# Key loads ahead of block stores, four rescale slots, seven open key groups at the feed-forward head, and one staging buffer for each piece of Wq and Wk

## The edit

Five things are done.

1. SyncE's queue: within a group's last chunk the next K load is issued first, then T, two block stores, the V load, and the other two stores. A finished block is written in place in its quarter of `o_sb` (the `x1o` tiles are gone), and VectorE waits for its store before it starts that quarter anew in the next group.
2. The rescale factors `s_al` and `s_lp` have four slots in place of two, and ScalarE waits for the accumulation of item i-4, not i-2.
3. The first unit's statistics, normalisation and first two transposes and mixes of the feed-forward part stand inside the last items of the attention.
4. The first unit's keys: seven PSUM banks are open at once, and the loop over the column chunks is outermost; transposes of chunk k+2 stand between. All feed-forward banks move by one.
5. Wq and Wk: 16 staging tiles, all 16 loads issued at once by SyncE; small constants are loaded behind them, three bias tiles by ScalarE. The first eviction of A stands ahead of the split of the bias sums.

```diff
-    s_al = const("s_al", [128, 2])
-    s_lp = const("s_lp", [128, 2])
+    s_al = const("s_al", [128, 4])
+    s_lp = const("s_lp", [128, 4])
...
+    stq = [at(f"stq{i}", 96 + 4 * i, [128, 1024]) for i in range(16)]
...
-        for p in range(32):
-            kk, side = p // 2, p % 2
-            if p >= 4:
+        for p in range(16):
+            e.dma_start(out=stq[p].ap(), in_=rows(W_NAMES[p % 2], p // 2)
+                        ).then_inc(q_ld[p], 16)
+        for dst, src in ((c_idb, idbd), (c_onb, onbd), (c_idf, idfd),
+                         (c_mask, maskd), (c_mur, murf), (c_muk, mukf),
+                         (c_eps, epsd), (bob, bobd)):
+            e.dma_start(out=dst.ap(), in_=src.ap()).then_inc(c_ld, 16)
+        for p in range(16, 32):
+            if p >= 20:
                 e.wait_ge(w_h, p - 3)
...
+        def store_x1(t):
+            s = epi_blk[t] % 4
+            e.wait_ge(gp_x1, t + 1)
+            e.dma_start(out=x1d.ap()[epi_blk[t]],
+                        in_=o_sb.ap()[:, s * 1024:(s + 1) * 1024]
+                        ).then_inc(x1_st[s], 16)
+            if t + 2 < NBLK:
+                e.dma_start(out=xb[t % 2].ap(), in_=xr3[epi_blk[t + 2]]
+                            ).then_inc(xb_ld[t % 2], 16)
...
-            if j == g:
-                for t in range(4 * g, 4 * g + 4):
-                    e.wait_ge(gp_x1, t + 1)
-                    e.dma_start(out=x1d.ap()[epi_blk[t]], in_=x1o[t % 3].ap()
-                                ).then_inc(x1_st[t % 3], 16)
-                    if t + 2 < NBLK:
-                        e.dma_start(out=xb[t % 2].ap(), in_=xr3[epi_blk[t + 2]]
-                                    ).then_inc(xb_ld[t % 2], 16)
             if n + 2 < NCK:
                 load_k(n + 2)
+            if j == g:
+                if g + 2 < NU:
+                    load_t(g + 2)
+                store_x1(4 * g)
+                store_x1(4 * g + 1)
+            if n + 2 < NCK:
                 load_v(n + 2)
-            if j == g and g + 2 < NU:
-                load_t(g + 2)
-            if n == NCK - 3:
+            if j == g:
+                store_x1(4 * g + 2)
+                store_x1(4 * g + 3)
+            if n == NCK - 4:
...
+        def keys(u, mo, k):
+
+            o = bank(c_u(u) + mo + 1)
+            wh = fw(f_w[0], k, 0, mo * 128, 128)
+            wl = fw(f_w[0], k, 1024, mo * 128, 128)
+            e.matmul(o, wh, hl(xk, k, 0, 0, 512), start=(k == 0), stop=False)
+            e.matmul(o, wh, hl(xk, k, 4096, 0, 512), start=False, stop=False)
+            mm = e.matmul(o, wl, hl(xk, k, 0, 0, 512), start=False,
+                          stop=(k == NCH - 1))
+            if k == NCH - 1:
+                mm.then_inc(pe_k, 1)
+
+        for i in range(NI + 2):
+            if i < NI:
+                scores(i)
+            if i == NI - 1:
+                transposes2(0, 0)
+            if 1 <= i <= NI:
+                weights_t(i - 1)
+            if i == NI:
+                transposes2(0, 1)
+            if i >= 2:
+                values(i - 2)
+
         for u in range(NU):
             if u == 0:
+
                 e.wait_ge(fw_ld[0], 16)
-            for mo in range(NCH):
-                g = c_u(u) + mo
-                bank_ready(g)
                 for k in range(NCH):
-                    if mo == 0:
-                        e.wait_ge(ac_kh, 8 * u + k + 1)
-                        e.wait_ge(gp_kl, 8 * u + k + 1)
-                    wh = fw(f_w[0], k, 0, mo * 128, 128)
-                    wl = fw(f_w[0], k, 1024, mo * 128, 128)
-                    e.matmul(bank(g), wh, hl(xk, k, 0, 0, 512),
-                             start=(k == 0), stop=False)
-                    e.matmul(bank(g), wh, hl(xk, k, 4096, 0, 512),
-                             start=False, stop=False)
-                    mm = e.matmul(bank(g), wl, hl(xk, k, 0, 0, 512),
-                                  start=False, stop=(k == NCH - 1))
-                mm.then_inc(pe_k, 1)
+                    e.wait_ge(ac_kh, k + 1)
+                    e.wait_ge(gp_kl, k + 1)
+                    for mo in range(7):
+                        if k == 0:
+                            bank_ready(c_u(0) + mo)
+                        keys(0, mo, k)
+                    if k + 2 < NCH:
+                        transposes2(0, k + 2)
+                bank_ready(c_u(0) + 7)
+                for k in range(NCH):
+                    keys(0, 7, k)
+            else:
+                for mo in range(NCH):
+                    bank_ready(c_u(u) + mo)
+                    for k in range(NCH):
+                        if mo == 0:
+                            e.wait_ge(ac_kh, 8 * u + k + 1)
+                            e.wait_ge(gp_kl, 8 * u + k + 1)
+                        keys(u, mo, k)
...
+        a_evict(0)
         split(acc_u.ap(), u_h.ap(), u_l.ap())
+        a_evict(1)
         e.scalar_tensor_tensor(s_cp.ap(), c_bq.ap(), 1.0, c_bk.ap(),
                                op0=OP.mult, op1=OP.mult,
                                accum_out=s_cc.ap())
@@ -788,7 +842,8 @@
         e.tensor_tensor(s_ccl.ap()[:, 0:1], s_cc.ap(), s_cch.ap()[:, 0:1],
                         op=OP.subtract)
         split(acc_c.ap(), ce_h.ap(), ce_l.ap())
-        for g in range(8):
+        pair(8)
+        for g in range(2, 8):
...
-            if i >= 1:
-                e.wait_ge(ac_p, i)
+            if i >= 2:
+                e.wait_ge(ac_p, i - 1)
...
+            if j == 0 and g > 0:
+                e.wait_ge(x1_st[s], 16 * g)
...
+                e.scalar_tensor_tensor(o, o, s_li.ap(), xb[t % 2].ap(),
+                                       op0=OP.mult, op1=OP.add
+                                       ).then_inc(dv_x1, 1)
...
+            if i == NI - 1:
+                mix(0, 0)
+            if i >= 2:
+                accumulate(i - 2)
+            if i == NI:
+                mix(0, 1)
+            if i == NI - 8:
+                ln2_stats(e)
+            if i == NI - 6:
+                ln2_norm(e, 0)
+
+
+        for c in range(2, NCH):
...
-                e.wait_ge(dv_o, i - 1)
                 e.wait_ge(gp_lo, i - 1)
                 e.wait_ge(pe_t, i - 1)
+            if i >= 4:
+                e.wait_ge(dv_o, i - 3)
```

More of the change, by code:

```diff
@@ L140, in build_core @@
     xb = [at(f"xb{i}", 130 + 4 * i, [128, 1024]) for i in range(2)]
-    x1o = [at(f"x1o{i}", 138 + 4 * i, [128, 1024]) for i in range(3)]
     f_w = [at("wk2", 0, [128, 16384], BF16), at("wr", 32, [128, 16384], BF16),
@@ L161, in build_core @@
     c_ld = sem("c_ld")
+    c_b = sem("c_b")
+    q_ld = [sem(f"q_ld{i}") for i in range(16)]
     w_ld = [sem(f"w_ld{i}") for i in range(4)]
@@ L198, in build_core @@
     gp_x1 = sem("gp_x1")
-    x1_st = [sem(f"x1_st{i}") for i in range(3)]
+    x1_st = [sem(f"x1_st{i}") for i in range(4)]
     fw_ld = [sem(f"fw_ld{i}") for i in range(3)]
@@ L276, in c_x @@
     def c_x(u, c):
-        return c if u == 0 else c_u(u - 1) + 16 + 2 * c
+        return 7 if u == 0 else c_u(u - 1) + 16 + 2 * c
     def c_v(u, i):
@@ L306, in sync_prog @@
             e.dma_start(out=stg[p % 4].ap(),
-                        in_=rows(W_NAMES[2 * (kk // 8) + side], kk % 8)
+                        in_=rows(W_NAMES[2 + p % 2], p // 2 - 8)
                         ).then_inc(w_ld[p % 4], 16)
@@ L409, in sync_prog @@
         e.dma_start(out=f_w[2].ap(), in_=wcd.ap()[2]).then_inc(fw_ld[2], 16)
-        for i in range(3):
-            e.wait_ge(x1_st[i], 16 * ((NBLK - i + 2) // 3))
+        for i in range(4):
+            e.wait_ge(x1_st[i], 16 * NU)
         load_x1r(e, 0)
@@ L430, in load_xin @@
         if u == 0:
-            for i in range(3):
-                e.wait_ge(x1_st[i], 32 if i == 0 else 16)
+            for i in range(4):
+                e.wait_ge(x1_st[i], 16)
         else:
@@ L497, in tensor_prog @@
         e.wait_ge(w_lg, 16)
-        e.wait_ge(c_ld, 16 * 11)
+        e.wait_ge(c_ld, 16 * 8)
         for i in range(16):
@@ L624, in values @@
             mm.then_inc(pe_pv, 1)
[L626 to L632, removed]
-        def bank_ready(g):
-            if g < 8:
-                if g < 2:
+        def bank_ready(g):
+            p = g - 8
+            if p < 0:
+                return
+            if p == 7:
+                e.wait_ge(dv_x2, 8)
+                return
+            if p < 8:
+                if p < 1:
                     e.wait_ge(ac_abs, NI)
-                elif g < 4:
+                elif p < 3:
                     e.wait_ge(dv_pt, NI)
                 else:
[L643 to L647, removed]
+                    e.wait_ge(dv_o, NI - 1 if p < 5 else NI)
                 return
@@ L662, in transposes2 @@
             g = c_x(u, c)
-            e.wait_ge(f_y, u + 1)
-            bank_ready(g)
+            if c == 0 or u > 0:
+                e.wait_ge(f_y, u + 1)
+            if u > 0:
+                bank_ready(g)
+            elif c == 0:
+                e.wait_ge(ac_abs, NI - 1)
```

(87 more changed lines are left out.)

## The computation

```python
x = x + attn(layernorm(x))        # x: (8, 4096, 1024) f32
x = x + ffn(layernorm(x))

def attn(x):                      # one head of width 1024, causal
    q, k, v = x @ Wq.T + bq, x @ Wk.T + bk, x @ Wv.T + bv
    s = q @ k.T / sqrt(1024)
    s = s * where(sign(s) == 0, 1, sign(s))     # that is |s|
    w = softmax(where(causal, s, -inf))
    return (w @ v) @ Wo.T + bo

def ffn(x):
    x_prev = x shifted by one token (zeros first)
    xr = mu_r * x + (1 - mu_r) * x_prev
    xk = mu_k * x + (1 - mu_k) * x_prev
    return sigmoid(xr @ W_r.T) * (square(relu(xk @ W_k.T)) @ W_v.T)
```

## Where the time went without the edit

| | |
|---|---|
| time, median of 2 runs | 3771.15 us (3668.99 and 3873.3) |
| the profiled execution: its time / span of its slowest core | 3539.7 us / 3538.1 us |
| spans of the 8 cores in it | 3512.3 to 3538.1 us |
| busy: TensorE / VectorE / ScalarE / GpSimd | 3383.7 / 1158.5 / 694.3 / 689.5 us |
| share of TensorE in the chain that ended last | 89% (DMA 4%, VectorE 2%) |
| mean DMA rate | 107 GB/s |

### One profiled run, no edit

How to read it: one execution, slowest core, us unless ns; L and a number is a source line. 1 busy time by engine, 2 the same in 40 slices (tenths; PEclk the granted TensorE clock), 3 DMA queues, 4 the chain that set the end, 5 groups by cost and what they waited for, 6 DMA issues and landing times.

```text
span 3538.1 us, 44433 instructions; the slowest of 8 cores (3512.3 to 3538.1 us)
## 1 busy us (share of the span) xinstructions
PE 3383.7 (96%) x16666; PEld 1601.4 (45%) x16666; DVE 1158.5 (33%) x1977; ACT 694.3 (20%) x1298; POOL 689.5 (19%) x548
## 2 busy tenths in 40 slices
PE   7999999999889998989989999997899999999999
PEld 3444444444444444444444444443344444444444
DVE  7543333321233232232232232225332343243140
ACT  3211111111112111212212221221212222222220
POOL 3036100000211111121021121112231332232141
PEclk9999999999999999999999999998799999999999
DMA  5267422123752424242242223232210120110110
GB/s 175 72 198 263 145 96 96 72 78 119 247 182 107 173 90 172 96 167 96 96 167 96 96 102 138 103 111 94 98 70 13 62 72 19 54 72 25 48 48 36
DMA packets 73647, 376.89 MB, mean 107 GB/s; under 512 B 7648, under 2 KB 7904, under 8 KB 65376
## 3 DMA queue, kind: packets, MB, share of 16 engines
q1 hardware_dynamic: 64944, 348.15, 28.1%
q0 software_dynamic: 6912, 25.17, 2.2%
q10 hardware_dynamic: 1584, 0.74, 0.1%
HBM read 277.57 MB, written 96.47 MB: 106 GB/s over the span
## 4 chain that ended last, share of the span: by engine, by line
PE 89%; DMA 4%; DVE 2%; DVEq 1%; POOL 1%; ACT 1%; issue 1%; ACTq 0%; SPq 0%; POOLq 0%
PE ps L700 6%; PE ps L702 6%; PE ps L701 6%; PE ps L621 6%; PE ps L623 6%; PE ps L622 6%; PE ps L579 6%; PE ps L581 6%; PE ps L583 6%; PE ps L685 3%; PE ps L689 3%; PE ps L687 3%; PE ps L555 3%; PE ps L539 3%; PE ps L541 3%; PE ps L558 3%
## 5 line engine op out<-in xcount | busy, mean ns | idle before, releaser
L1278 POOL TENSOR_TENSOR phl<-p_sb,phl 128x512 bf16<-128x512 f32 (+2 forms) x144 | 157.9, 1097 | 1848.6 <-ACT phl L1178 1833.8
L579 PE MATMUL ps<-K,T 128*128 128x512 bf16 (+3 forms) x1152 | 421.6, 368 | 63.8 <-DMA K<-kd 59.3
L581 PE MATMUL ps<-K,T 128*128 128x512 bf16 (+3 forms) x1152 | 421.1, 368 | 0.0
L583 PE MATMUL ps<-K,T 128*128 128x512 bf16 (+3 forms) x1152 | 420.4, 367 | 0.0
L621 PE MATMUL ps<-V,pT 128*128 128x512 bf16 x1056 | 405.6, 384 | 0.5
L622 PE MATMUL ps<-V,pT 128*128 128x512 bf16 x1056 | 405.7, 384 | 0.0
L623 PE MATMUL ps<-V,pT 128*128 128x512 bf16 x1056 | 405.6, 384 | 0.0
L919 DVE COPY pT<-ps 128x1024 bf16<-128x1024 bf16 x120 | 82.9, 691 | 544.6 <-PE ps L599 544.6
L967 DVE SCALAR_TENSOR_TENSOR o_sb<-o_sb,s_al,ps 128x1024 f32<-128x1024 f32 x112 | 143.4, 1280 | 350.1 <-PE ps L623 350.0
L685 PE MATMUL ps<-xk,wk 128*128 128x512 bf16 x512 | 199.3, 389 | 24.3 <-POOL xk L1290 24.3
L579 PEld LDWEIGHTS ps<-K,T 128*128 128x128 bf16 x1152 | 114.6, 99 | 191.7 <-issue 76.1
(11 more groups left out here) (166 smaller groups left out, 4860.6 us busy)
## 6 DMA issues: line engine op xcount, KB each, us to landing
K<-kd SPq DMA_DIRECT2D x36, 2048.0 KB, 8.0
V<-vd SPq DMA_DIRECT2D x36, 2048.0 KB, 9.4
xa<-x SPq DMA_DIRECT2D x32, 512.0 KB, 17.4
kd<-yT SPq DMA_DIRECT2D x8, 2048.0 KB, 15.9
td<-tS SPq DMA_DIRECT2D x8, 2048.0 KB, 7.4
vd<-vS SPq DMA_DIRECT2D x32, 512.0 KB, 3.2
T<-td SPq DMA_DIRECT2D x8, 2048.0 KB, 22.6
xb<-x SPq DMA_DIRECT2D x32, 512.0 KB, 5.4
```

The costliest lines, as they stand in the source:

```text
L579: e.matmul(out, th, hl(kk, k, 0, 0, n), start=(k == 0), stop=False)
L581: e.matmul(out, th, hl(kk, k, 4096, 0, n), start=False, stop=False)
L583: mm = e.matmul(out, tl, hl(kk, k, 0, 0, n), start=False, stop=(k == NCH - 1))
```

## Forecast, written ahead of the run

TensorE was taken to bound the kernel, busy 3383.7 of 3538.1 us, so only its waits and clock could be won. 56 + 27 + 15 + 15 + 10 = 123 us off 3771 us gave 3648 us, range 3405 to 3745 us.

## Timing with the edit

New time over old: 0.9527, so faster.

| | before | after |
|---|---|---|
| median of all runs | 3696.37 us (8 runs, 3529.85 to 3943.94) | 3371.22 us (10 runs, 3369.23 to 3898.9) |
| ratio of the comparable runs | | 0.9527, interval 0.9513 to 0.9542 |
| span of the slowest core, profiled | 3538.1 us | 3370.2 us |
| mean granted clock, 8 cores | 0.974 to 0.982 | 0.997 to 0.998 |
| TensorE busy | 3383.7 us | 3319.9 us |

The account below looks back on a forecast made before the run.

Parts of the forecast that it names:

- from 3771 us the time comes to 3648 us: Whole kernel: the 123 us sum taken off a starting time of 3771 us, though the level was called uncertain.
- the sum of 123 us: Whole kernel: 56 for K, 27 and 15 at the feed-forward head, 15 for exponentials, 10 at the start.
- the attention's part of the sum: Attention: 56 us off TensorE's 59.3 us of K waits and about 15 us off 23.5 us for exponentials.
- clock term for the feed-forward head alone: Feed-forward head: granted clock of 0.81 for 100 us, worth 19 us, of which 15 us were taken off.
- With the load first it starts when the buffer is free: Seven group ends: K load issued most of a chunk ahead of its use, 56 us off 59.3 us of waits.
- 15 us for the four slots: Group ends: ScalarE waits for the accumulation two items back; slots take about 15 us off 23.5 us of exponential waits.
- 27 us of idle time: Feed-forward head: with seven groups open the keys run at nearly TensorE's pace, 27 us of idle time off.
- 10 us off a wait of 15.0 us for the first split: Start: loads ahead of the constants and the earlier eviction cut TensorE's 15.0 us wait by 10 us.
- should cost nothing: VectorE's new wait for a store before a quarter is started anew has more than an item's time: no cost.
- The strongest counter-case: Attention: a denser TensorE is granted less clock and gives back all of the gain, time about 3790 us.

## Looking back

### Why the prediction was right on the direction and wrong on the time

The prediction was 3648 us, range 3405 to 3745 us, for a change of -123 us; measured was 3371 us, outside the range, and a change of -157 us (against 3528 us before) to -167 us (by the ratio of 0.9527).

**The main cause of the gain** is that ScalarE's exponentials no longer wait for VectorE's accumulation two items back. Behind that wait stood the weights' low half, the bias addition of a finished block, its store and, in the kernel before, the K load queued behind the store, and TensorE waited for all of these in the attention. Four slots for the rescale factors and the bias addition one item earlier, put alone into the kernel before, with the queue's order unchanged, took 3395 us (ratio 0.9623, interval 0.9595 to 0.9651): 132 of the 157 us. The waits for K fell from 59.3 to 24.1 us with the slots alone, which took 3431 us, and to none with both. The K load moved ahead of the stores ends the K waits too, so the two edits overlap and their gains alone (about 67 us for the order, 98 us for the slots) do not add up.

**The level.** The step "from 3771 us the time comes to 3648 us" failed first. It started from the median of two timed runs, 3669 and 3873 us; the comparable level of the kernel before is 3527 to 3542 us, where its profiled execution stood (3540 us), and the same sum from there gave 3417 us. The text named that figure and still put the likeliest case on the other. From the right level the sum of 123 us is still 34 to 44 us short.

**The size.** The step that failed next is the attention's part of the sum, 71 us (56 for K, 15 for exponentials) with nothing for the clock: the attention took 118.7 us less in the traces. TensorE's idle time accounts for 83.1 us, since the waits for low halves of the weights (14.9 us before, 3.8 us after) went as well. Its busy time fell by the other 35.6 us with the same matmuls, and some 28 us of that are clock (an estimate from busy time and granted clock in windows of 1 us). The prediction had a clock term for the feed-forward head alone. Around the K wait of 8.8 us that ended at 1576 us of the span, the kernel before ran like this (columns: the stretch, its length, busy us and counts of TensorE, its weight load, VectorE, ScalarE and GpSimd, granted clock, DMA share, GB/s):

```profile
1564.00:1576.00 12.00, 3.29 (x16) 1.27 (x13) 1.22 (x1) 1.43 (x3) 1.15 (x1) 0.85 0.96 297
1576.00:1584.00 8.00, 7.88 (x36) 3.59 (x37) 0.44 (x1) 0.69 (x1) 0.00 (x0) 0.80 1.05 439
1584.00:1592.00 8.00, 8.00 (x39) 3.60 (x37) 2.20 (x5) 1.61 (x4) 0.09 (x1) 1.00 0.70 297
```

The clock is still down when TensorE is back at work: 0.50 from 1576 to 1578 us, 0.72 to 1580 us, then 1.00. That costs about 1.5 us behind this wait. That the clock falls after a wait and costs work behind it is also what the Trainium skill describes in "TensorE: Matmul & The Clock Gate", section "HAM oscillation — how this bites in real kernels", where a wait for a DMA is paid again as a slow start; this trace agrees, with 0.80 of full clock in the 8 us behind the wait (a mean of 2.4 and 1.2 GHz). Over the whole attention, idle time taken off was worth 1.4 times its length (118.7 us for 83.1 us). Not all of the clock belongs to the K waits: by the same windows the stretches around them hold some 15 of the 33 us lost before, and the rest lies elsewhere in the attention.

**K waits.** 56 us were taken off for a K load issued ahead of the stores. "With the load first it starts when the buffer is free" was right as a mechanism: K first, alone in the kernel before, ends all 59.3 us of the K waits and brings about 67 us by the two of its three comparable runs that agree. But the kernel after does not need it. With the stores put first again in the kernel after there is still no K wait, and it takes 3357 us in one run, 13 us less than the kernel after. The prediction read the wait by its releaser, the K load, and by the queue's order, and did not follow the chain through the store back to ScalarE and VectorE, nor weigh that the change also moves GpSimd's bias addition up by one item.

**Exponentials.** Predicted were 15 us for the four slots, and the waits for exponentials themselves fell by 14.8 us, from 23.5 to 8.7 us. But the slots do more. With the accumulation waited for two items back again in the kernel after, it takes 60 us more: the waits for exponentials and low halves are 40.0 us longer, TensorE is busy 26.7 us longer at a lower clock, and other waits are some 8 us shorter. Put alone into the kernel before, the slots also took 35 us off the waits for K. This was the most under-sized term.

**The head of the feed-forward part.** Predicted 42 us (27 us of idle time, 15 us of clock), measured 45.7 us on the cores that were profiled, which is close in part by luck. The 15 us of clock came from a stretch at 0.81 that only two cores of the profiled execution of before had; in the same 100 us the others stand at 0.96 to 1.00, and these six gained 28 to 31 us from the last product with V to the end. With one key group at a time put back, the kernel after takes 23 us more, 19.6 us of it idle time; that is what seven groups are worth, against 27 us of idle time predicted. The normalisation and two mixes moved ahead account for the other 4 to 7 us, as that kernel's part from the last product with V to the end (1058 to 1060 us) is still shorter than that of the six cores before (1062 to 1065 us).

**The start.** Predicted 10 us off a wait of 15.0 us for the first split, measured 3.4 us. That wait fell only to 13.6 us, and 5.3 us of waits for VectorE's split came in. All 16 loads in flight let GpSimd run its splits almost back to back, and VectorE's operations beside them are slow. Kernel after, VectorE:

```profile
17.67 3.15 DVE L799 SCALAR_TENSOR_TENSOR acc_u<-stq,c_bk,acc_u 128x1024 f32<-128x1024 f32 x1
...
43.75 1.28 DVE L799 SCALAR_TENSOR_TENSOR acc_u<-stq,c_bk,acc_u 128x1024 f32<-128x1024 f32 x1
```

The first runs beside a split of GpSimd, the second after GpSimd's last one of this stage. VectorE's three operations on a pair of pieces took 9.2 us (14.91 to 24.11 us) while GpSimd was busy and 3.8 us after it. In the kernel before only one of the three was slow as a rule, and a pair took 5.7 us. So VectorE was done with the last pair at 54.3 us against 57.4 us before, 3.1 us earlier. Predicted was a saving from the earlier loads and eviction, with no price on what would run side by side. That nothing else at the start matters was only read from the traces, not tried.

**The stores.** That VectorE waits for a block's store before it starts that quarter anew "should cost nothing". This was right of the wait it named: no wait of VectorE or TensorE is put down to such a store. The cost of the new order was elsewhere, in the residual loads behind the K and T loads: 53.7 us of VectorE's idle time against 17.6 us with the stores first.

**The strongest counter-case**, a denser TensorE granted less clock that gives back all of the gain, did not come: the mean clock of the cores rose from between 0.974 and 0.982 to between 0.997 and 0.998. Its time of 3790 us does not follow from its own words either, as giving back all of the gain ends at the 3771 us that the sum started from.

### What to carry to other kernels

When a wait ends on a DMA, follow the chain through that DMA's issue to what the queue waited for, and on to the engine behind that; a deeper buffer two engines away can do much of what a reorder of the queue does, and bring more besides (here about 98 us against 67 us, each alone). Where TensorE is the bound, price a wait with the clock it costs behind it, read from the granted clock of the next few microseconds. Take the level of a forecast from the execution that was profiled when its sum is read there, and read a slow stretch on all cores before it is put into a sum.

### What the runs showed of the hardware

- VectorE's two-input operations of 128x1024 f32 took 1.28 us alone and 3.15 us beside a GpSimd `tensor_tensor` of 2.2 to 2.5 us. That fits an operation that is held until the other ends. GpSimd's split from 29.47 us ran for 2.54 us, and the operation that VectorE began at 29.94 us ended at 33.08 us, 1.07 us after it. The Trainium skill says the same in "SBUF — State Buffer", section "SBUF: two separate sides": VectorE, for an operation with two inputs in SBUF, and GpSimd share a pair of ports as an exclusive lock, and whichever starts second is blocked. These traces agree, with 1.28 against 3.15 us.
- Waits of at most 8.0 us each in the attention of the kernel after with the accumulation waited for two items back came with a mean granted clock of 0.992, against 0.997 without them. From 1300 to 1500 us, where no wait is over 2.1 us and they are 5.0 us in all, the clock reads 0.99 against 1.00.
- A load of 512 KB (`xb`) took 24.8 us from issue to landing at the head of the attention, with K and T loads of 2 MB each and the first feed-forward weights (4 MB) issued ahead of it in the 27 us before. With the stores first in the queue, where of these the weights alone are ahead, the same load took 13.5 us. The median of such loads is 10.9 us in the kernel after, 4.9 us with the stores first and 5.4 us in the kernel before.
